# Eight products an item instead of twelve for the source part of an edge network, with a second VectorE add

## The chip, the cores and the metric

The kernel runs on one core of one Trainium2 chip. The metric is the device time of one execution in microseconds, lower is better. Before the change it is 4930.21 us, the median of three runs (4929.12 to 4936.6).

## The reference

Four graph layers follow one another on 6250 nodes with 64 features and 200000 edges. After each layer the result is added to the node features, which are then normalised. The first three layers sum rows of neighbours and multiply the sums by small matrices. The fourth is the one that this change is in; it works on every edge:

```
pair   = concat(x[src], x[dst])                # 200000 x 128
h      = relu(pair @ W1 + b1)                  # 200000 x 64
inter  = h @ W2 + b2
gate   = sigmoid(inter @ Wg + bg)
summed = segment_sum(inter * gate, src)        # 6250 x 64
x      = layernorm(x + summed / max(counts, 1))
```

`pair @ W1` is split by the kernel into a source part A = x @ W1[:64] and a destination part B = x @ W1[64:], both formed once per node. An edge then needs A[src] + B[dst].

## The kernel before

The first half of the program sorts the edges by source, counts them into an adjacency matrix and computes the first three layers. The fourth layer's edge loop starts at about 2109 us and takes the rest of the time but for some 30 us.

The edges, sorted by source, are cut into 391 groups of 512 (G = 4 blocks of 128 edges). A group whose edges have sources in two tiles of 128 nodes is worked on twice, once per tile; so there are 440 items (ITEMS), each one pair of a group and a source tile. One turn of the loop holds four items, and each engine runs its own copy of the loop:

- GpSimd (`gather_group`) fetches the rows of B for a group from the table `b_table` in HBM, by four indirect DMAs of 128 rows each (L1132), into BGT, a ring of 8 groups. Before the first of the four it waits until the group that held this slot has been used: `b_added` must have reached the number of the last item that used it (L1124 and the lines by it). Ahead of the fourth it waits for the group before to land and then raises `groups_landed`.
- SyncE loads the 512 source numbers of an item, broadcast to all partitions, into SROW (L1261).
- ScalarE (`copy_part`, L1423) copies the source tile's A, split into three bf16 parts of 64 columns side by side (192 columns), into AT.
- VectorE (`make_hot_t`, L934) compares SROW with the partition number and so makes OT, 128 x 512, one column per edge with a 1 in the row of its source.
- TensorE (`edge_rows`, L1784) multiplies: for each of the four blocks, the block of OT as stationary operand against the three parts of AT in turn, 64 columns each, accumulated in PSUM. That is twelve products an item; A[src] for the 512 edges then stands in 256 columns of one bank (6 or 7, by turns).
- VectorE (`add_b`, L943) adds these 256 columns to the gathered rows and writes the sum to BT, then raises `b_added`. Before it, it waits for `rows_ready` (TensorE) and for `groups_landed` (GpSimd).
- TensorE (`turn_rows`, L1795) transposes BT once `b_added` is there; ScalarE (`hidden`, L1432) applies bias and relu; TensorE (`interact`, L1804) multiplies by W2 and W2 Wg; ScalarE (`gate`, L1441) takes the sigmoid; VectorE (`gated`, L960) multiplies.
- VectorE (`make_hot`, L952) makes the one-hot blocks for the sum by source, TensorE (`sum_edges`, L1816) multiplies by them, VectorE (`add_sum`, L969) adds the result to the totals.

The order in each engine's queue is written out by hand, items interleaved. TensorE takes `edge_rows(i)`, `turn_rows(i-1)`, `interact(i-2)`, `sum_edges(i-3)`. VectorE takes `add_b(i-2)`, `make_hot_t(i)`, `gated(i-4)`, `add_sum(i-5)`, `make_hot(i-1)`. ScalarE takes `hidden(i-1)`, `gate(i-2)`, `copy_part(i+2)`. So three engines' waits hang on `b_added`: TensorE's transposes, GpSimd's next gather and TensorE's products two items on, which write the same bank.

Of the kernel before, what the change touches and what calls it, by code (L numbers as in the profile page):

```python
# [15 lines left out]
P = 128  # L16
NODES = 6250
EDGES = 200000
D = 64
# [69 lines left out]
G = 4  # L89
# [53 lines left out]
def build_gnn(nc, x_in, src_in, dst_in, w0, b0, u1, v1, w2l, b2l, w1, b1, w2, b2, wg, bg, out):  # L143
# [11 lines left out]
    with ExitStack() as ctx:  # L155
# [3 lines left out]
        def sem(name):  # L159
            return ctx.enter_context(nc.semaphore(name))  # L160
# [138 lines left out]
        def ring(count, size, dt):  # L299

            nonlocal at
            n = count * size * (2 if dt == F32 else 1)
            v = spare[:, at:at + n]
            at += n
            return (v.bitcast(F32) if dt == F32 else v).rearrange("p (s n) -> p s n", s=count)

        BGT = ring(RING, G * D, F32).rearrange("p s (j f) -> p s j f", j=G)
        BT = ring(4, G * D, F32)
        AT = ring(4, 3 * D, BF16)
        SROW = ring(4, G * P, BF16)  # L310
        OT = ring(2, G * P, BF16)
# [6 lines left out]
        ps = ctx.enter_context(nc.psum_tensor("ps", [P, 8, 512], F32))  # L318
# [92 lines left out]
        h_ps_ready = sem("h_ps_ready")  # L411
        rows_ready = sem("rows_ready")
        b_added = sem("b_added")
        turn_passed = sem("turn_passed")
        h_ready = sem("h_ready")
        g_ps_ready = sem("g_ps_ready")
# [47 lines left out]
        def _(e):  # L464
# [12 lines left out]
            for b in range(7):  # L477
                ins = e.tensor_scalar(part_i[:, b:b + 1], part_i[:, b:b + 1], b, 1,
                                      ALU.logical_shift_right, ALU.bitwise_and)
# [52 lines left out]
            for n, s in enumerate(plan):  # L532
# [8 lines left out]
                for half in range(halves):  # L541
# [10 lines left out]
                    def view(t, high, down):  # L552
                        if ck is None:
                            return t.rearrange("p (a t c) -> p a t c", t=2, c=1 << cj)[:, :, high, :]
                        lo, hi = min(cj, ck), max(cj, ck)
                        w = t.rearrange("p (a t b u c) -> p a t b u c", t=2, u=2, c=1 << lo,
                                        b=1 << (hi - lo - 1))
                        return w[:, :, down, :, high, :] if ck > cj else w[:, :, high, :, down, :]

                    if s["kind"] == "sign":  # L560
                        c = s["bit"] - COL_BITS
                        ins = e.tensor_scalar(b, a, sign[:, c:c + 1], None, ALU.mult)
                    else:
                        for down in ((0,) if ck is None else (0, 1)):
                            for high in (0, 1):
                                op = ALU.min if high == down else ALU.max
                                if s["unflip"]:
                                    ins = e.scalar_tensor_tensor(out=view(b, high, down), in0=view(a, 1, down),
                                                                 scalar=-1.0, in1=view(a, 0, down),
                                                                 op0=ALU.mult, op1=op)  # L570
                                else:
                                    ins = e.tensor_tensor(view(b, high, down), view(a, 0, down),  # L572
                                                          view(a, 1, down), op)
# [38 lines left out]
            w1, s1, q1, base, slot = (item_w[:, n, :] for n in range(5))  # L612
# [105 lines left out]
            with e.Fori(0, NI // HOTS // 2) as r:  # L718
                for h in range(2):
# [5 lines left out]
                    for k in range(HOTS):  # L725
                        if k % 4 == 0:
                            e.wait_ge(item_done, r * (2 * HOTS) + (h * HOTS + k + 4 + HOTS))
                        ins = e.tensor_scalar(hot_dst[:, k, :], iota_c[:], rel_col[:, bass.ds(i0 + k, 1)], None,  # L728
                                              ALU.is_equal)
# [207 lines left out]
            def add_b(i, s):  # L937

                g = e.snap(e.value_load(group_tab[0:1, bass.ds(i, 1)], min_val=0, max_val=GROUPS))  # L939
                slot = e.snap(e.value_load(slot_tab[0:1, bass.ds(i, 1)], min_val=0, max_val=RING - 1))  # L940
                e.wait_ge(rows_ready, i + 1)
                e.wait_ge(groups_landed, g)
                e.tensor_tensor(BT[:, s, :], ps[:, 6 + s % 2, 0:G * D],  # L943
                                BGT[:, bass.ds(slot, 1), :, :].rearrange("p s j f -> p (s j f)"), ALU.add
                                ).then_inc(b_added, 1)

            def make_hot(i, s, first):

# [25 lines left out]
            for i in range(8):  # L974
                if i >= 2:
                    add_b(i - 2, (i - 2) % 4)
                make_hot_t(i, i // 4, i % 4, i < 2)
                if i >= 4:
                    gated(i - 4, i % 2, i < 6)
                if i >= 5:  # L980
                    add_sum(i - 5, (i - 5) % 2)
                if i >= 1:
                    make_hot(i - 1, (i - 1) % 4, i < 5)
            with e.Fori(2, ITEMS // 4) as r:
                for s in range(4):
                    i = 4 * r + s
                    add_b(i - 2, (s + 2) % 4)
                    make_hot_t(i, r, s, False)
                    gated(i - 4, s % 2, False)
                    add_sum(i - 5, (s + 1) % 2)  # L990
                    make_hot(i - 1, (s + 3) % 4, False)
            make_hot(ITEMS - 1, (ITEMS - 1) % 4, False)
            for i in (ITEMS - 2, ITEMS - 1):
                add_b(i, i % 4)
# [490 lines left out]
        def _(e):  # L1485
# [32 lines left out]
            for k, n in enumerate(turns):  # L1518
# [7 lines left out]
                for m in range(COLS // P):  # L1526
                    if m == 0:
                        e.wait_ge(half_sorted, k + 1)
                    if m == COLS // P // 2:
                        e.wait_ge(sorted_step, stages[n])  # L1530
                    ins = e.transpose(turn_ps[:, m * P:(m + 1) * P], keys[plan[n]["src"]][:, m * P:(m + 1) * P],
                                      ident[:])
# [4 lines left out]
            for m in range(COLS // P):  # L1537
                ins = e.transpose(turn_ps[:, m * P:(m + 1) * P], keys[last % 2][:, m * P:(m + 1) * P], ident[:])
                if m % 4 == 3:
                    ins.then_inc(s_turned, 1)  # L1540
            for m in range(16):
# [3 lines left out]
                         stop=(m == 15))  # L1545
                if m % G == G - 1:
                    ins = e.matmul(ps[0:1, 4, 64:64 + NT], ones_b[:],
                                   below[:, m, WPT:WINDOWS].rearrange("p (t v) -> p t v", v=WPT)[:, :, 0],
                                   start=(m == G - 1), stop=(m == 15))
            ins.then_inc(starts_summed, 1)  # L1550
            e.wait_ge(starts_copied, 1)
            for k in range(WB):
                n = min(P, WINDOWS - k * P)
                ins = e.matmul(ps[0:n, 4, k:k + 1], starts_row[:, k * P:k * P + n], ones[0:1, 0:1], start=True,
                               stop=True)
            ins.then_inc(below_used, 1)
            for k in range(WB):
                n = min(P, WINDOWS - k * P)
                e.wait_ge(past_made, k + 1)
                for b in range(NIB):  # L1560
                    ins = e.matmul(ps[:, 4, 128 + 3 * b:131 + 3 * b], past[0:n, k % 2, b * P:(b + 1) * P],
                                   sel[0:n, k, :], start=(k == 0 and b == 0), stop=(k == WB - 1),
                                   skip_group_check=True)
# [17 lines left out]
            for b in range(ITEM_BLOCKS):  # L1581
                ins = e.matmul(ps[:, 4, 112 + b:113 + b], item_cmp[:, b * P:(b + 1) * P], ones[0:NT, 0:1],
                               start=True, stop=True)
# [6 lines left out]
            for g, (part, n, f) in enumerate(FILL_ORDER):  # L1590
# [3 lines left out]
                for b in range(4 * f, min(4 * f + 4, NIB)):  # L1594
                    ins = e.transpose(ps[:, g % 7, (b - 4 * f) * P:(b - 4 * f + 1) * P], sources[n][:, b, :], ident[:])
# [7 lines left out]
            with e.Fori(0, NI // HOTS // 2) as r:  # L1603
                e.load(packed, pack_tab[0:1, bass.ds(r * (2 * HOTS // PACK), 2 * HOTS // PACK)])
                for k in range(2 * HOTS):
# [3 lines left out]
                    if k % 8 == 0:  # L1609
# [3 lines left out]
                             start=False, stop=False, skip_group_check=True).then_inc(item_done, 1)  # L1613
# [162 lines left out]
            def edge_rows(i, s, first):  # L1776

                e.wait_ge(at_ready, i + 1)
                e.wait_ge(ot_ready, i + 1)
                if not first:  # L1780
                    e.wait_ge(b_added, i - 1)
                for j in range(G):
                    for k in range(3):
                        ins = e.matmul(ps[:, 6 + s % 2, j * D:(j + 1) * D], OT[:, s % 2, j * P:(j + 1) * P],  # L1784
                                       AT[:, s, k * D:(k + 1) * D], start=(k == 0), stop=(k == 2))
                ins.then_inc(rows_ready, 1)

            def turn_rows(i, s, first):
# [32 lines left out]
            for i in range(8):  # L1821
                edge_rows(i, i % 4, i < 2)
                if i >= 1:
                    turn_rows(i - 1, (i - 1) % 4, i < 3)
                if i >= 2:
                    interact(i - 2, i % 2, i < 4)
                if i >= 3:
                    sum_edges(i - 3, (i - 3) % 4, i < 5)
            with e.Fori(2, ITEMS // 4) as rnd:
                for s in range(4):  # L1830
                    i = 4 * rnd + s
                    edge_rows(i, s, False)
                    turn_rows(i - 1, (s + 3) % 4, False)
                    interact(i - 2, s % 2, False)
                    sum_edges(i - 3, (s + 1) % 4, False)
# [28 lines left out]
```

## Time and profile before

| | |
|---|---|
| median of three runs | 4930.21 us |
| the profiled execution | 4938.49 us |
| its span | 4936.8 us |
| TensorE busy (products) | 3793.0 us, 77% |
| VectorE busy | 2362.0 us, 48% |
| ScalarE busy | 1756.8 us, 36% |
| GpSimd busy | 1565.6 us, 32% |
| mean granted TensorE clock | 0.687 |

The profile is one execution. A row of the grouped view has the line, the engine and operation, the tiles (written <- read), the shape and the count; then the busy time and the mean of one; then the idle time of that engine just ahead of them and what ended it. "issue" is time in which the engine waited for nothing that the profile shows, "remote" an end of waiting that the profile could put down to no engine of the core. PE is TensorE's products and PEld its weight loads, DVE VectorE, ACT ScalarE, POOL GpSimd, SP SyncE.

### The profile page before, as it was taken

The numbers are of one execution on the slowest core, as the hardware profiler recorded it, in microseconds if no ns is written. First come the engines' busy times: TensorE is split into PE (matmuls) and PEld (weight loads), VectorE is DVE, ScalarE is ACT, GpSimd is POOL, SyncE is SP. The second block draws the span as 40 slices with busy tenths as digits, with TensorE's granted clock in tenths as the row PEclk, the third lists the DMA queues.
The fourth block names the chain that finished last, engine by engine and source line by source line (L and its number), as shares of the span: only waits on it lengthen the run. The fifth ranks groups of instructions, "written<-read, shape, count | busy, mean of one in ns | idle before, by whom it ended". The sixth has DMA issues, their size and how long they took to land. (4 is left out here: it accounts for less than half of the span.)

```text
span 4936.8 us, 130776 instructions
## 1 busy us (share of the span) xinstructions
PE 3793.0 (77%) x40587; PEld 3220.3 (65%) x40588; DVE 2362.0 (48%) x7074; ACT 1756.8 (36%) x3946; POOL 1565.6 (32%) x1680
## 2 busy tenths in 40 slices
PE   6872788888798989847777777777777777777776
PEld 3441344444598989847777777777777777777776
DVE  9999899999502111143333333333333333333334
ACT  7861688888400000122222222222222222222223
POOL 0000100000000000155555555555555555555552
PEclk9985899999899999955555555555555555555555
DMA  1000122222698888621111111111111111111111
GB/s 39 4 2 9 74 104 108 108 104 109 231 332 301 319 302 320 223 51 39 40 40 38 40 40 39 41 39 39 39 40 39 40 40 38 40 40 39 39 41 31
DMA packets 182945, 444.91 MB, mean 90 GB/s; under 512 B 53003, under 2 KB 111635, under 8 KB 157039
## 3 DMA queue, kind: packets, MB, share of 16 engines
q1 hardware_dynamic: 131475, 387.96, 22.9%
q0 software_dynamic: 51040, 53.55, 5.1%
q8 instruction: 106, 1.74, 0.1%
q10 hardware_dynamic: 252, 1.08, 0.1%
q14 instruction: 72, 0.59, 0.0%
HBM read 356.29 MB, written 86.12 MB: 90 GB/s over the span
## 5 line engine op out<-in xcount | busy, mean ns | idle before, releaser
L1132 POOL DMA_INDIRECT x<-b_table,gidx x1568 | 1484.2, 947 | 1263.6 <-DVE x L943 826.5
L1432 ACT ACTIVATE x<-ps,b1col 64x256 f32<-64x256 f32 x880 | 411.2, 467 | 1743.9 <-remote 1553.3
L1804 PE MATMUL ps<-w2cat,x 65*128 65x128 f32 x3520 | 855.1, 423 | 17.8 <-issue 17.4
L1816 PEld LDWEIGHTS ps<-x 128*128 128x128 f32 x3520 | 805.0, 333 | 32.3 <-issue 24.4
L1804 PEld LDWEIGHTS ps<-w2cat,x 65*128 65x128 f32 x3520 | 801.9, 332 | 31.5 <-issue 20.3
L1816 PE MATMUL ps<-x 128*128 128x65 f32 x3520 | 800.1, 404 | 28.0 <-issue 22.3
L1784 PE MATMUL ps<-x 128*128 128x64 bf16 x5280 | 468.1, 239 | 450.2 <-issue 432.1
L943 DVE TENSOR_TENSOR x<-ps,x 128x256 f32<-128x256 f32 x440 | 186.8, 425 | 1215.9 <-remote 638.2
L1784 PEld LDWEIGHTS ps<-x 128*128 128x128 bf16 x5280 | 417.7, 138 | 522.6 <-issue 521.3
L1612 PE MATMUL ps<-rows 128*128 128x448 bf16 x2272 | 614.6, 399 | 148.0 <-DVE rows L728 70.3
L1612 PEld LDWEIGHTS ps<-rows 128*128 128x128 bf16 x2272 | 328.8, 145 | 433.8 <-issue 308.8
L728 DVE TENSOR_SCALAR rows<-iota_c,x 128x448 bf16<-128x448 bf16 x2272 | 577.2, 330 | 26.0 <-PE ps L1612 24.6
L952 DVE TENSOR_SCALAR x<-iota_f,stage 128x128 f32<-128x128 f32 x1760 | 427.2, 307 | 124.9 <-issue 120.0
L1638 PE MATMUL ps<-x,rows 128*128 (+1 forms) x13230 | 411.3, 194 | 51.3 <-issue 33.1
L1638 PEld LDWEIGHTS ps<-x,rows 128*128 128x128 bf16 x13230 | 401.2, 98 | 61.5 <-issue 55.3
L1795 PE MATMUL ps<-ident,x 128*128 128x128 f32 x880 | 291.5, 435 | 182.5 <-DVE x L943 155.0
L1347 ACT ACTIVATE stage<-ps 128x448 bf16<-128x448 f32 x700 | 387.6, 557 | 116.9 <-PE ps L1612 107.0
L572 DVE TENSOR_TENSOR x<-x 128x512 f32<-128x512 f32 (+5 forms) x570 | 394.3, 750 | 16.1 <-ACT x L1308 10.5
L1331 ACT ACTIVATE ps<-zero_col 128x448 f32<-128x448 f32 x707 | 395.6, 570 | 0.0
L1638 PE MATMUL ps<-x 128*128 (+1 forms) x8820 | 274.3, 194 | 24.1 <-issue 23.9
L1638 PEld LDWEIGHTS ps<-x 128*128 128x128 bf16 x8820 | 265.8, 98 | 27.0 <-issue 26.8
L1795 PEld LDWEIGHTS ps<-ident,x 128*128 128x128 f32 x880 | 131.3, 208 | 218.3 <-issue 214.8
(272 smaller groups left out, 2509.3 us busy)
## 6 DMA issues: line engine op xcount, KB each, us to landing
rows<-adjacency SPq DMA_DIRECT2D x90, 1024.0 KB, 5.3
adjacency<-stage SPq DMA_DIRECT2D x50, 1568.0 KB, 5.2
x<-adjacency SPq DMA_DIRECT2D x60, 1024.0 KB, 5.8
x<-src_rows SPq DMA_DIRECT2D x440, 128.0 KB
rows<-adjacency SPq DMA_DIRECT2D x90, 544.0 KB, 4.8
x<-adjacency SPq DMA_DIRECT2D x60, 544.0 KB, 5.4
x<-b_table,gidx POOLq DMA_INDIRECT x1568
key_rows<-x ACTq DMA_DIRECT2D x1, 1024.0 KB, 4.4
```

Of the source, the lines that this page charges most:

```text
L572: ins = e.tensor_tensor(view(b, high, down), view(a, 0, down), view(a, 1, down), op)
L728: ins = e.tensor_scalar(hot_dst[:, k, :], iota_c[:], rel_col[:, bass.ds(i0 + k, 1)], None, ALU.is_equal)
L952: ins = e.tensor_scalar(OS[:, s, j, :], iota_f[:], src_items[:, bass.ds(G * i + j, 1)], None, ALU.is_equal)
L1132: e.indirect_dma_start(out=BGT[:, s, j, :], out_offset=None, in_=b_table, in_offset=bass.IndirectOffsetOnAxis(ap=gidx[:, u * G + j:u * G + ...
L1331: e.activation(ps[:, bank, 0:WIN], repeat(zero_col[:], WIN), ACT.Copy).then_inc(evicted, 1)
L1432: ins = e.activation(pair[:, :, h, :], ps[h * D:(h + 1) * D, u, 0:2 * P].rearrange("p (a n) -> p a n", n=P), ACT.Relu, bias=b1col[h * D:(h ...
L1612: e.matmul(psf[:, bass.ds(at_bank, WIN)], hot_src[:, k // HOTS, :, k % HOTS], hot_dst[:, k % HOTS, :], start=False, stop=False, skip_group ...
L1638: ins = e.matmul(acc_ps[:, t, :], tile_rows[n][:, c:c + P], x3[:, bass.ds(r * SLOTS + ((layer + 1) % 2 * NTP + n), 1), k * D:(k + 1) * D]. ...
L1784: ins = e.matmul(ps[:, 6 + s % 2, j * D:(j + 1) * D], OT[:, s % 2, j * P:(j + 1) * P], AT[:, s, k * D:(k + 1) * D], start=(k == 0), stop=( ...
L1795: ins = e.transpose(ps[:, s % 2, j * P:(j + 1) * P], BT[:, s, j * P:(j + 1) * P], ident[:])
L1804: ins = e.matmul(ps[:, 2 + u, j * P:(j + 1) * P], H[0:D + 1, u, j * P:(j + 1) * P], w2cat[:], start=True, stop=True)
L1816: ins = e.matmul(ps[:, 4 + u, 0:D + 1], OS[:, s, j, :], MG[:, u, j, :], start=(j == 0), stop=(j == G - 1))
```

## The change

The three bf16 parts are no longer multiplied one by one. For each block, the first product takes the first two parts together, 128 columns, and writes them side by side into 128 columns of PSUM. The second takes the third part and accumulates it on the first 64 of these columns. That makes eight products an item, and the bank is used in its full 512 columns. The sum of the two halves is left to VectorE: `add_b` adds the first half to the gathered rows as before, and then, after a wait on its own new semaphore `half_added`, a second instruction of the same size adds the second half to what the first wrote. `b_added` is raised by the second.

```diff
+        half_added = sem("half_added")
...
-                e.tensor_tensor(BT[:, s, :], ps[:, 6 + s % 2, 0:G * D],
-                                BGT[:, bass.ds(slot, 1), :, :].rearrange("p s j f -> p (s j f)"), ALU.add
-                                ).then_inc(b_added, 1)
+                both = ps[:, 6 + s % 2, :].rearrange("p (j k f) -> p j k f", j=G, k=2)
+                to = BT[:, s, :].rearrange("p (j f) -> p j f", j=G)
+                e.tensor_tensor(to, both[:, :, 0, :],
+                                BGT[:, bass.ds(slot, 1), :, :].rearrange("p s j f -> p (s j) f"), ALU.add
+                                ).then_inc(half_added, 1)
+                e.wait_ge(half_added, i + 1)
+                e.tensor_tensor(to, to, both[:, :, 1, :], ALU.add).then_inc(b_added, 1)
...
                 for j in range(G):
-                    for k in range(3):
-                        ins = e.matmul(ps[:, 6 + s % 2, j * D:(j + 1) * D], OT[:, s % 2, j * P:(j + 1) * P],
-                                       AT[:, s, k * D:(k + 1) * D], start=(k == 0), stop=(k == 2))
+                    hot = OT[:, s % 2, j * P:(j + 1) * P]
+                    e.matmul(ps[:, 6 + s % 2, j * 2 * D:(j + 1) * 2 * D], hot, AT[:, s, 0:2 * D], start=True, stop=False)
+                    ins = e.matmul(ps[:, 6 + s % 2, j * 2 * D:j * 2 * D + D], hot, AT[:, s, 2 * D:3 * D],
+                                   start=False, stop=True)
                 ins.then_inc(rows_ready, 1)
```

## Rows read from the trace of the kernel before

**Rows 1.** Page, part 2: busy tenths of TensorE and GpSimd in 40 equal slices
```profile
PE   6872788888798989847777777777777777777776
...
POOL 0000100000000000155555555555555555555552
```

**Rows 2.** Grouped by line, 2109 to 4894 us: the loop's source products and adds
```profile
L1784 PE MATMUL ps<-x 128*128 128x64 bf16 x5280 | 468.1, 239 | 450.2 <-issue 432.1 <-ACT x L1423 16.3
...
L943 DVE TENSOR_TENSOR x<-ps,x 128x256 f32<-128x256 f32 x440 | 186.8, 425 | 1215.9 <-remote 638.2 <-issue 341.5 <-PE ps L1784 234.8
L960 DVE TENSOR_TENSOR x<-x,ps 128x256 f32<-128x256 f32 x437 | 181.5, 415 | 131.1 <-ACT x L1441 96.6 <-issue 33.8
```

**Rows 3.** Waits of the whole span: us in total, times, longest us
```profile
ACT x L1432 <- remote: 1553.3, 188, 30.9
POOL x L1132 <- DVE x L943: 826.5, 194, 10.9
...
PEld ps L1784 <- issue: 521.3, 584, 16.6
...
DVE x L943 <- PE ps L1784: 234.8, 67, 6.1
```

**Rows 4.** Timeline, all engines, 3517 to 3532 us: start, us, engine, line, operation
```profile
3517.14 0.42 DVE L943 TENSOR_TENSOR x<-ps,x 128x256 f32<-128x256 f32 x1 [6.85 <-remote]
...
3518.35 0.94 POOL L1132 DMA_INDIRECT x<-b_table,gidx  x1 [3.12 <-DVE x L943]
...
3522.05 0.42 DVE L943 TENSOR_TENSOR x<-ps,x 128x256 f32<-128x256 f32 x1 [1.45 <-issue]
...
3527.09 0.94 POOL L1132 DMA_INDIRECT x<-b_table,gidx  x1 [0.30 <-issue]
3527.57 0.11 PEld L1784 LDWEIGHTS ps<-x 128*128 128x128 bf16 x1 [0.63 <-issue]
...
3528.28 0.21 PE L1784 MATMUL ps<-x 128*128 128x64 bf16 x1 [1.21 <-issue]
...
3530.64 0.42 DVE L943 TENSOR_TENSOR x<-ps,x 128x256 f32<-128x256 f32 x1 [2.56 <-PE ps L1784]
...
3531.85 0.94 POOL L1132 DMA_INDIRECT x<-b_table,gidx  x1 [3.81 <-DVE x L943]
```

**Rows 5.** Timeline of GpSimd: the loop's start, a run of one group, another start
```profile
2109.07 1.16 POOL L1132 DMA_INDIRECT x<-b_table,gidx  x1 [0.34 <-POOL gidx L1112]
...
2153.03 0.94 POOL L1132 DMA_INDIRECT x<-b_table,gidx  x1 [0.30 <-issue]
...
3282.62 0.94 POOL L1132 DMA_INDIRECT x<-b_table,gidx  x1 [0.73 <-issue]
...
3289.99 0.97 POOL L1132 DMA_INDIRECT x<-b_table,gidx  x1 [2.40 <-DVE x L943]
...
3505.56 0.94 POOL L1132 DMA_INDIRECT x<-b_table,gidx  x1 [7.64 <-DVE x L943]
```

**Rows 6.** Timeline of VectorE: two linked instructions, and adds that end cycles
```profile
2103.87 0.69 DVE L770 TENSOR_TENSOR rows<-T,x 128x512 f32<-128x512 f32 x1
2104.60 0.43 DVE L771 CAST x<-rows 128x512 bf16<-128x512 f32 x1
...
2159.83 0.42 DVE L943 TENSOR_TENSOR x<-ps,x 128x256 f32<-128x256 f32 x1 [22.33 <-remote]
...
3507.78 0.42 DVE L943 TENSOR_TENSOR x<-ps,x 128x256 f32<-128x256 f32 x1 [1.17 <-issue]
```

**Rows 7.** Busy time by stretch: start:end, length, each engine's busy us, clock, DMA
```profile
2138.00:2159.50 21.50, 0.00 (x0) 0.00 (x0) 0.00 (x0) 0.00 (x0) 12.27 (x13) 0.50 0.12 27
2159.50:4864.00 2704.50, 2072.87 (x12919) 1947.51 (x12920) 945.65 (x3448) 716.43 (x1728) 1453.74 (x1545) 0.50 0.17 40
```

**Rows 8.** Timeline of TensorE after the last gather, 4863 to 4868 us
```profile
4863.51 0.84 PE L1784 MATMUL ps<-x 128*128 128x64 bf16 x12
...
4867.94 0.84 PE L1784 MATMUL ps<-x 128*128 128x64 bf16 x12
```

## The prediction

> **What bounds the kernel now.** I read the page's slices first: GpSimd has work only in the last 23 of 40, and there at an even five tenths, beside TensorE at seven [rows 1]. That even stretch is the edge loop, 2109 to about 4906 us, 57% of the span, and the change lies in it alone. The view by stretch says that none of its engines is full: from 2159.5 to 4864 us TensorE's products are busy 2072.87 of 2704.5 us, GpSimd 1453.74, VectorE 945.65 [rows 7]. So the loop is bound by waiting. What the waiting is, the list of waits says: GpSimd waits 194 times for VectorE's add, 826.5 us in all, and ScalarE 188 times for something the profile can't name, 1553.3 us [rows 3].
>
> The timeline shows how these hang together. GpSimd gets leave from the add at 3517.14, starts a gather at 3518.35, issues eight indirect DMAs (two groups) 1.25 us apart, the last at 3527.09, and then stands until the add at 3530.64 lets it start again at 3531.85: 13.5 us for two groups [rows 4]. In the first 4 us of such a run all engines work at full pace. Then they fall to a crawl: TensorE's instructions come one at a time, 0.7 us apart (3527.57, 3528.28), in the midst of a block that has no wait in it [rows 4]. The crawl ends some 1.7 us after the last gather's record. Its end follows the gathers, not the engines' own work: after 36 DMAs issued in one run (2109.07 to 2153.03 [rows 5]) the add comes at 2159.83 [rows 6], 50.8 us after the start or 1.41 us a DMA; after eight (3505.56 [rows 5] to the add at 3517.14 [rows 4]) it comes after 11.6 us, 1.45 a DMA. From 2138 to 2159.5 us no engine but GpSimd did anything [rows 7]. What makes the crawl I can't tell from the trace. I take it as a stretch that the gathers set and that the change doesn't touch.
>
> So the loop is a cycle: gathers of two groups, crawl, its end, one add, 0.8 us until GpSimd starts again (3517.56 to 3518.35 [rows 4]). The add after the crawl is on the path. Everything that TensorE does in the crawl, or beside the gathers, is not.
>
> **The change, part by part.** *TensorE, twelve products to eight.* Twelve take 0.84 us [rows 8], one of them 0.24 [rows 2], so a pair of weight load and product follows the one before after (0.84 - 0.24)/11 = 0.055 us. That is 64 columns at 1.2 GHz (0.053), the level that a granted clock of 0.50 means [rows 7]. Four products of 128 columns and four of 64 have as many columns in all, 768, so I take no saving. If instead each pair costs 0.055 us whatever its width, four pairs fewer save 0.22 us an item; where it could show is where the add was released by these products, 67 times [rows 3]: 67 x 0.22 = 15 us at most. Below nothing isn't excluded, but the columns are the same and I see no loss. The Trainium skill (TensorE: Matmul & The Clock Gate, LDWEIGHTS) puts a weight load at its columns over 1.2 GHz, 107 ns for 128, whatever the product's width; by that, as an estimate, four loads fewer would save 0.43 us an item, 29 us over the 67 adds. Twelve such loads would take 1.28 us and the row has twelve pairs in 0.84 [rows 8], so here the trace disagrees.
>
> *VectorE, a second add.* It has the shape of the first (425 ns) and the operands of L960, one from SBUF and one strided from PSUM (415 ns) [rows 2]. It waits for the first by a semaphore; two linked instructions of VectorE stand 0.04 us apart (2103.87 + 0.69 to 2104.60 [rows 6]). So `b_added` comes 0.42 + 0.04 = 0.46 us later. No row shows an add that reads half a PSUM bank in strides beside gathered rows, but both neighbours are within 10 ns of one another, so the price is firm: 0.455 to 0.465. Behind it in VectorE's queue stand L934 (OT), `gated`, `add_sum` and `make_hot`. Nothing waits for these at once in free flow: VectorE is busy 945.65 of 2704.5 us [rows 7], and after the last gather TensorE goes from one item to the next in 4.43 us (4863.51 to 4867.94 [rows 8]) without waiting for the adds, which then take 0.46 of slack. That cover is gone at the end of each crawl.
>
> There 0.46 us goes straight onto the cycle. GpSimd's 194 waits for L943 [rows 3] are 194 times 0.46 us. In some cycles a group belongs to two items and two adds follow one another before GpSimd is let go; such a stall is near 7.7 us long instead of 3.1 to 3.8 (7.64 [rows 5], 3.12 and 3.81 [rows 4]). I count 38 of 7 us and more on GpSimd's timeline, so 38 more adds on the path. (194 + 38) x 0.46 = 107 us. Least: the 67 adds that TensorE's products released aren't lengthened in sum, 232 - 67 = 165, times 0.46 less the 15 above: 61 us.
>
> *The step of the crawl.* VectorE's own instructions are held in it too. Where the earlier add of the cycle starts 2.22 us after GpSimd's restart (3505.56 [rows 5], 3507.78 [rows 6]), the add after the crawl starts at 11.58 (3517.14); where it starts at 3.70 (3522.05), that is at 12.29 (3530.64) [rows 4]. Counted so over the 166 cycles of eight DMAs, 92 are early and 74 late, with the border near 3.25 us and 0.6 us between the two. Now 0.46 us more stands on VectorE ahead of the crawl. 17 cycles lie between 2.7 and 3.25 and go over the border: 17 x 0.6 = 10 us. Of the 74 late ones I let half lose one step of 0.6 more: 22 us. Bounds: none, and a whole step of 0.7 us at each of the 232.
>
> *GpSimd's second group.* It needs the earlier add of the cycle. That ended at 3522.47 (4.12 after the restart) and would end at 4.58; with the 0.8 us of restart the fifth DMA could go at 5.4 instead of 5.0. Since the crawl follows from 1.41 us a DMA (four take 5.64), a fifth DMA that is 0.4 late doesn't move its end: nothing. If that fails, see the last rival.
>
> Sum: 107 + 32 = 139 us. On the profiled execution's 4938.5 (span 4936.8) that is 5077; on the median, 4930.2, it is 5069. I say **5070 us**, with 4990 (61 more) to 5200 (232 x (0.46 + 0.7) = 269 more) as this case's own range.
>
> **The rivals.** *The crawl goes by instructions, and fewer shorten it: faster.* TensorE's weight loads of these products stood 521.3 us in "issue", 584 times [rows 3]: that is the crawl, in its steps. If the end of the crawl is the moment at which TensorE has got through its instructions, a third fewer of them takes a third of it, 174 us, and 107 go to the add: 67 us gained, 4863 us. It decides as soon as the gain per cycle passes 0.46 us, one step of 0.7. For it: the crawl stands almost always in this block. Against it: 36 DMAs, eight, and four (3282.62 to an add that let GpSimd go on at 3289.99 [rows 5]) end it in proportion to the DMAs.
>
> *The add is hidden anyway.* If what ends last after the crawl is the gathered rows themselves or ScalarE's late start, 0.46 us disappears in it: 4930. Against it: GpSimd starts 0.8 us after the add, and nothing else is due.
>
> *The second add falls into the crawl.* If it is held for a step or two, `b_added` misses the second group and runs fall apart into single groups. Such a run exists: 3282.62 to 3289.99, 7.37 us for one group [rows 5]; with 0.46 that is 7.83 us. The loop now takes 2704.5 us for some 384 groups [rows 7], 7.04 each. 384 x 0.79 = 303 us more, 5233 us.
>
> **How the numbers follow.** A measurement of this kernel can tell about 0.2% from no change, 10 us. The forecast gets 66%, the crawl by instructions 15%, the hidden add 8%, the runs of one group 11%. So faster 15%, within 0.2% 8%, slower 77%. For eight in ten I reach from 4880, which takes in the hidden add and the faster case where its saving is small, to 5220, short of most of the runs of one group.
>
> **What would show it.** L943 as two adds of 0.42 us, 0.46 from start to start, 880 instead of 440; the block of `edge_rows` still 0.84 us; GpSimd's stalls 3.6 to 4.3 us where they are 3.1 to 3.8, and near 8.6 where 7.7, still about 200 of them and mostly after eight DMAs; the after-crawl add still 11.6 or 12.2 us after GpSimd's restart. I am wrong if the runs between GpSimd's stalls change their length, or if the crawl ends earlier than 11.3 us after the start of eight gathers: then it depends on what the other engines do.

## The result and the profile after

The changed kernel takes 4957.67 us in the median of ten runs (4941.19 to 4974.2), the kernel before 4930.18 in ten runs beside them. The ratio is 1.0055, with a 95% interval of 1.0038 to 1.0072: slower by 27 us, some 0.55%. The forecast was slower by 139. The profiled execution took 4955.64 us (span 4953.9), 17 more than that of before.

The grouped view of the kernel after, 2109 to 4910 us, with the same columns as [rows 2]:

```profile
L1789 PE MATMUL ps<-x 128*128 128x128 bf16 x1760 | 348.5, 298 | 25.5 <-issue 25.5
L1790 PE MATMUL ps<-x 128*128 128x64 bf16 x1760 | 324.9, 257 | 6.3 <-issue 6.2
...
L946 DVE TENSOR_TENSOR x<-ps,x 128x256 f32<-128x256 f32 x439 | 186.4, 425 | 1298.8 <-remote 846.0 <-issue 393.2 <-PE ps L1790 57.1
L950 DVE TENSOR_TENSOR x<-x,ps 128x256 f32<-128x256 f32 x439 | 184.8, 421 | 15.1
L965 DVE TENSOR_TENSOR x<-x,ps 128x256 f32<-128x256 f32 x436 | 180.5, 414 | 122.0 <-ACT x L1446 79.1 <-issue 40.9
```

The second add (L950) costs 421 ns and stands 15.1 us in all (0.03 us each) behind the first, as forecast. What I had not forecast stands in the products' lines: [rows 2] has 432.1 us of "issue" ahead of L1784, and the two lines that replace it have 31.7 together.

The waits of the kernel after, us in total, times, longest:

```profile
ACT x L1437 <- remote: 1470.3, 181, 23.9
DVE x L946 <- remote: 846.0, 149, 16.3
POOL x L1137 <- DVE x L950: 817.1, 190, 10.8
...
PEld ps L1801 <- issue: 755.6, 313, 16.8
...
DVE x L946 <- PE ps L1790: 57.1, 17, 5.1
...
PEld ps L1789 <- issue: 26.5, 8, 16.8
```

GpSimd's waits for the add (L1137) are as many and as long as in [rows 3], 817.1 us against 826.5, although each now has a second add in it. TensorE's wait in the crawl moved from the source products to the transposes behind them (L1801, 755.6 us). In the kernel before, the transposes' line was

```profile
PEld ps L1795 <- issue: 214.8, 243, 22.6
```

And the add was released by products 17 times instead of 67. The timeline shows one cycle of eight gathers of the kernel after (start, us, engine, line, operation):

```profile
2970.75 0.42 DVE L965 TENSOR_TENSOR x<-x,ps 128x256 f32<-128x256 f32 x1 [0.16 <-ACT x L1446]
...
2971.13 0.94 POOL L1137 DMA_INDIRECT x<-b_table,gidx  x1 [3.51 <-DVE x L950]
...
2974.34 0.42 DVE L946 TENSOR_TENSOR x<-ps,x 128x256 f32<-128x256 f32 x1 [1.63 <-issue]
...
2974.80 0.42 DVE L950 TENSOR_TENSOR x<-x,ps 128x256 f32<-128x256 f32 x1
...
2978.92 0.25 PEld L1789 LDWEIGHTS ps<-x 128*128 128x128 bf16 x1
...
2979.71 0.26 PE L1790 MATMUL ps<-x 128*128 128x64 bf16 x1
2979.87 0.94 POOL L1137 DMA_INDIRECT x<-b_table,gidx  x1 [0.30 <-issue]
2982.57 0.95 ACT L1437 ACTIVATE x<-ps,b1col 64x256 f32<-64x256 f32 x2 [8.59 <-remote]
2982.78 0.42 DVE L946 TENSOR_TENSOR x<-ps,x 128x256 f32<-128x256 f32 x1 [4.92 <-remote]
2983.24 0.42 DVE L950 TENSOR_TENSOR x<-x,ps 128x256 f32<-128x256 f32 x1
...
2984.44 0.94 POOL L1137 DMA_INDIRECT x<-b_table,gidx  x1 [3.63 <-DVE x L950]
```

The eight products are through in one go, from 2978.92 to 2979.97, before the engines stand still; ScalarE comes free at 2982.57, 11.44 us after GpSimd's restart at 2971.13, and the add follows 0.21 later. Beside it a late cycle of the kernel before, the one of [rows 4] that starts at 3518.35, between the rows shown there:

```profile
3518.45 0.42 DVE L960 TENSOR_TENSOR x<-x,ps 128x256 f32<-128x256 f32 x1 [0.62 <-ACT x L1441]
...
3528.97 0.11 PEld L1784 LDWEIGHTS ps<-x 128*128 128x128 bf16 x1 [1.30 <-issue]
3529.66 0.43 PE L1784 MATMUL ps<-x 128*128 128x64 bf16 x5 [1.17 <-issue]
...
3529.81 0.95 ACT L1432 ACTIVATE x<-ps,b1col 64x256 f32<-64x256 f32 x2 [8.55 <-remote]
```

ScalarE comes free after the same time, 3529.81 - 3518.35 = 11.46 us. But products are still left over, and the add comes only at 3530.64 [rows 4], 0.83 us behind ScalarE. So a cycle's length has two parts: the end of the crawl, and what is left over between it and the add. I took both parts from the timelines of all cycles of eight gathers with one add in the stall, as means in us from GpSimd's restart. "Earlier add" is the one in the midst of the gathers:

| kernel | cycles | earlier add | of them after 3.25 | ScalarE free | the add | left over | add to restart | whole cycle |
|---|---|---|---|---|---|---|---|---|
| before | 132 | 2.87 | 51 | 11.51 | 11.90 | 0.39 | 1.21 | 13.11 |
| after | 120 | 2.76 | 3 | 11.44 | 11.49 | 0.05 | 1.66 | 13.15 |
| `twelve_two_adds` | 129 | 2.76 | 0 | 11.51 | 11.65 | 0.13 | 1.66 | 13.31 |
| `half_wait` | 130 | 3.04 | 46 | 11.49 | 12.03 | 0.55 | 1.21 | 13.24 |
| `eight_one_add` | 125 | 2.86 | 45 | 11.44 | 11.77 | 0.33 | 1.21 | 12.98 |
| `two_parts` | 123 | 2.88 | 49 | 11.45 | 11.76 | 0.31 | 1.21 | 12.97 |

From before to after the add's way to GpSimd's restart grew by 0.45 us, and the left-over time shrank by 0.34. The late cycles, of which I expected more, are gone. They are what was left over for the most part: in the kernel before, the 81 early cycles leave 0.21 us and the 51 late ones 0.69, in the kernel after 116 early ones leave 0.01. GpSimd's stalls in these cycles, which were to grow, are 3.40 us in the mean before and 3.41 after. A run of gathers ends in this table at a pause of more than 0.6 us. With the cut at 2 us it is 138 cycles before and 125 after, 53 and 7 of them late, and 0.46 and 0.12 us left over: the same picture.

### The profile page after: what moved, and what is told of

The parts are those of the page before. It is cut to its first block, busy times and chain, and to the rows that moved or that the text cites. A ratio compares the mean times of both kernels' runs of the same rounds, so it can differ in the third digit from the quotient of the medians.

```text
span 4953.9 us, 127696 instructions
## 1 busy us (share of the span) xinstructions
PE 3705.9 (75%) x38827; PEld 3181.0 (64%) x38828; DVE 2526.1 (51%) x7514; ACT 1766.2 (36%) x3946; POOL 1566.5 (32%) x1680
## 4 chain that ended last, share of the span: by engine, by line
PE 28%; DVE 19%; another core or an unknown queue 18%; issue 16%; DVEq 10%; ACT 5%; ACTq 2%; DMA 1%; POOL 0%; SPq 0%; PEldq 0%; POOLq 0%
PE ps L1643 13%; DVE x L573 8%; PE ps L1617 7%; DVE rows L729 4%; DVEq L940 3%; DVEq L941 3%; PE ps L1810 2%; PE ps L1822 2%; DVE x L957 2%; PE ps L1801 2%; DVE x L946 2%; DVEq L970 2%; ACTq L1425 1%; ACT x L1437 1%
## 5 line engine op out<-in xcount | busy, mean ns | idle before, releaser
L1137 POOL DMA_INDIRECT x<-b_table,gidx x1568 | 1485.6, 947 | 1279.0 <-DVE x L950 817.1
L1810 PE MATMUL ps<-w2cat,x 65*128 65x128 f32 x3520 | 848.4, 422 | 18.9 <-issue 15.1
L1801 PE MATMUL ps<-ident,x 128*128 128x128 f32 x880 | 291.3, 435 | 695.4 <-DVE x L950 493.2
L1801 PEld LDWEIGHTS ps<-ident,x 128*128 128x128 f32 x880 | 131.9, 209 | 756.4 <-issue 755.6
L957 DVE TENSOR_SCALAR x<-iota_f,stage 128x128 f32<-128x128 f32 x1760 | 394.9, 296 | 21.5 <-issue 13.5
L1789 PE MATMUL ps<-x 128*128 128x128 bf16 x1760 | 348.5, 298 | 25.5 <-issue 25.5
L1790 PE MATMUL ps<-x 128*128 128x64 bf16 x1760 | 324.9, 257 | 6.3 <-issue 6.2
L1789 PEld LDWEIGHTS ps<-x 128*128 128x128 bf16 x1760 | 304.0, 173 | 26.6 <-issue 26.5
```

The lines of the kernel that those rows point to most:

```text
L957: ins = e.tensor_scalar(OS[:, s, j, :], iota_f[:], src_items[:, bass.ds(G * i + j, 1)], None, ALU.is_equal)
L1137: e.indirect_dma_start(out=BGT[:, s, j, :], out_offset=None, in_=b_table, in_offset=bass.IndirectOffsetOnAxis(ap=gidx[:, u * G + j:u * G + ...
L1789: e.matmul(ps[:, 6 + s % 2, j * 2 * D:(j + 1) * 2 * D], hot, AT[:, s, 0:2 * D], start=True, stop=False)
L1801: ins = e.transpose(ps[:, s % 2, j * P:(j + 1) * P], BT[:, s, j * P:(j + 1) * P], ident[:])
L1810: ins = e.matmul(ps[:, 2 + u, j * P:(j + 1) * P], H[0:D + 1, u, j * P:(j + 1) * P], w2cat[:], start=True, stop=True)
```

## The experiments

The first four kernels take the two halves of the change apart.

**Twelve products and two adds** (`twelve_two_adds`). The products are those of before in width and number, the adds those of after:

```diff
-                    e.matmul(ps[:, 6 + s % 2, j * 2 * D:(j + 1) * 2 * D], hot, AT[:, s, 0:2 * D], start=True, stop=False)
-                    ins = e.matmul(ps[:, 6 + s % 2, j * 2 * D:j * 2 * D + D], hot, AT[:, s, 2 * D:3 * D],
-                                   start=False, stop=True)
+                    c = j * 2 * D
+                    e.matmul(ps[:, 6 + s % 2, c:c + D], hot, AT[:, s, 0:D], start=True, stop=False)
+                    e.matmul(ps[:, 6 + s % 2, c:c + D], hot, AT[:, s, 2 * D:3 * D], start=False, stop=True)
+                    ins = e.matmul(ps[:, 6 + s % 2, c + D:c + 2 * D], hot, AT[:, s, D:2 * D], start=True, stop=True)
```

> The second add alone: twelve products of 64 columns as before, the second part into columns of its own, and the two adds of the changed kernel. Theory A (two terms that nearly cancel: the second add costs 0.46 us at each of about 220 releases of GpSimd, some 100 us, and the eight products give back some 75 us since their block no longer runs into the crawl's steps): 5030 to 5070 us, TensorE's loads of these products in issue for 500 us as before. Rival B (the products change nothing, the second add is for the most part hidden): as the changed kernel, 4957 us.

Measured: 4977.88 us beside 4934.55, ratio 1.0094 (1.0081 to 1.0107). The second add alone costs 43 us, less than half of the 107, and the eight products then give back 0.3 to 0.4%, some 16 to 20 us. The waits of this kernel:

```profile
POOL x L1137 <- DVE x L950: 854.7, 196, 10.7
...
PEld ps L1790 <- issue: 178.2, 198, 16.7
PEld ps L1792 <- issue: 167.6, 196, 2.0
PEld ps L1791 <- issue: 156.4, 186, 2.0
```

The steps of the crawl are back in the products, 502 us over three lines as against 521.3 in [rows 3]. Yet the late cycles stay away (0 of 129 in the table). So it is the second add that removed them, not the products. The expectation had the two terms that nearly cancel, but both too large.

**Eight products and one add** (`eight_one_add`), the other half:

```diff
-                                ).then_inc(half_added, 1)
-                e.wait_ge(half_added, i + 1)
-                e.tensor_tensor(to, to, both[:, :, 1, :], ALU.add).then_inc(b_added, 1)
+                                ).then_inc(b_added, 1)
```

> The eight products alone: the changed kernel without its second add, so the second of the three parts is left out of the sum. Theory A: the changed kernel less about 100 us, 4850 to 4870 us, GpSimd's stalls near 3.0 us, the add after the crawl at 11.5 us in nearly all cycles. Rival B: as the kernel before, 4930 us.

Measured: 4927.27 beside 4934.55, ratio 0.9986 (0.9976 to 0.9995), 7 us faster. Its waits:

```profile
POOL x L1135 <- DVE x L946: 775.0, 183, 9.8
...
PEld ps L1787 <- issue: 27.7, 12, 16.6
```

The steps in the products are gone here too (27.7 us), and the time hardly follows: ScalarE comes free at 11.44 instead of 11.51, and the late cycles are there as before (45 of 125). The 75 us that the expectation gave to the products aren't there; the rival's 4930 us is what came. From this kernel to the one after is the price of the second add with eight products: 0.7%, 30 to 35 us.

**Two parts of three** (`two_parts`) and **one part** (`one_part`): before, with fewer products of the old width.

```diff
-                    for k in range(3):
+                    for k in range(2):
...
-                                       AT[:, s, k * D:(k + 1) * D], start=(k == 0), stop=(k == 2))
+                                       AT[:, s, k * D:(k + 1) * D], start=(k == 0), stop=(k == 1))
```

> The kernel before with two of the three bf16 parts: eight products of 64 columns and one add; the third part is left out of the sum. Theory A, where the number of products counts and not their columns: as eight_one_add within 10 us, 4850 to 4870. If the columns count, 0.21 us an item less on TensorE, up to 90 us below eight_one_add. Rival B: 4930 us.

Measured: 4920.14, ratio 0.9975 (0.9963 to 0.9987), 14 us faster. Eight narrow products do the same as eight of mixed width: in the table the two kernels are within 0.02 us. What little there is goes by the number of instructions as far as the cycles tell; the intervals of the two times overlap, so a few microseconds for the columns aren't excluded.

`one_part` has 1 and 0 in place of 2 and 1 in this diff.

> The kernel before with one of the three parts: four products of 64 columns, one add; two parts are left out. Theory A as a threshold (the block has to fit into what TensorE has room for when the crawl sets in): no more than two_parts, 4850 to 4870 us. Rival C (every product less shortens the crawl by its steps): as much again as from twelve to eight, some 75 us below two_parts, 4785 us.

Measured: 5012.03, ratio 1.0157 (1.0139 to 1.0176). Neither theory had that: the least work of all is the slowest of these kernels. Its timeline:

```profile
3000.97 0.94 POOL L1132 DMA_INDIRECT x<-b_table,gidx  x1 [3.19 <-DVE x L943]
...
3003.57 0.42 DVE L943 TENSOR_TENSOR x<-ps,x 128x256 f32<-128x256 f32 x1 [1.15 <-issue]
...
3009.78 0.94 POOL L1132 DMA_INDIRECT x<-b_table,gidx  x1 [0.30 <-issue]
3010.23 0.42 DVE L943 TENSOR_TENSOR x<-ps,x 128x256 f32<-128x256 f32 x1 [4.39 <-issue]
...
3011.44 0.94 POOL L1132 DMA_INDIRECT x<-b_table,gidx  x1 [0.71 <-issue]
```

The second add of the cycle gets through while GpSimd still issues (3010.23, after the restart at 3000.97), GpSimd goes on after a pause of 0.71 us, and the run grows to twelve gathers. The runs no longer have one length. Between stalls of more than 2 us there are 68 runs of twelve and 77 of eight, where before had 7 and 172. From restart to restart a run of twelve takes 1.82 us a gather here, one of eight 1.78; those of eight in the kernel before take 1.75. That is where the time goes; why a run of twelve costs more a gather than one of eight I can't show. It does show that less work in the crawl isn't simply less time, and that its end isn't set by the gathers alone: in 49 of this kernel's 76 cycles of eight ScalarE came free between 8.5 and 10.8 us after the restart.

**The half wait** (`half_wait`) tests the reading of the table. If the late cycles vanish because GpSimd restarts 0.46 us later, an earlier restart must bring them back. In the kernel after, GpSimd waits for the first add alone, which is the one that reads the gathered rows:

```diff
-                    e.wait_ge(b_added, used)
+                    e.wait_ge(half_added, used)
```

> The changed kernel with one wait altered: GpSimd's gather waits for the first of the two adds (the one that reads the gathered rows) and no longer for the second. Theory A (revised: of the second add only what delays GpSimd's restart costs, and TensorE's transposes and VectorE's own chain have cover from ScalarE's gate): it gives back what the second add cost, 43 us by the run with twelve products and two adds, so 4910 to 4930 us, GpSimd's stalls 0.46 us shorter than in the changed kernel. Rival B (the cost is in TensorE's wait for the sum): 4950 to 4960 us, as the changed kernel. Rival C (an earlier restart moves the next add past the border of the crawl's steps again): GpSimd's stalls 3.1 and 3.7 us in two kinds as before the change, the time between.

Measured: 4966.49 beside 4933.02, ratio 1.0066 (1.0054 to 1.0078). The 0.46 us were taken off the path, and nothing was gained. The waits:

```profile
POOL x L1137 <- DVE x L946: 842.3, 203, 10.3
...
PE ps L1801 <- DVE x L950: 522.2, 193, 8.0
...
DVE x L946 <- PE ps L1790: 130.4, 43, 4.8
```

GpSimd stands longer than in the kernel after (842.3 against 817.1 us), and the add is released by the products 43 times instead of 17. In the table the restart is back at 1.21, 46 of 130 cycles are late again and the left-over time is 0.55: what the earlier restart saves it loses behind the crawl. Rival C had said so of the late cycles, but expected the time between the two kernels and early stalls of 3.1 us; they are 3.39. For the late cycles are only about half of the loss. They leave 0.71 us, and the 85 early ones leave 0.43, where those of the kernel after leave 0.01. TensorE's transposes still wait for the second add here, and that ends 0.46 us later behind the restart than in the kernel after. So rival B may have the other half; no run separates the two.

**Half of the gathers** (`half_gathers`, `after_half_gathers`) asks whether the gathers make the crawl. Two of the four gathers of a group are left out, in the kernel before and in the kernel after:

```diff
-                for j in range(G):
-                    if j == G - 1 and (not first or s >= GLAG):
-                        e.wait_ge(b_landed[(s - GLAG) % RING], 16 * G * (rnd + (s >= GLAG)))
+                for j in range(G // 2):
+                    if j == G // 2 - 1 and (not first or s >= GLAG):
+                        e.wait_ge(b_landed[(s - GLAG) % RING], 8 * G * (rnd + (s >= GLAG)))
```

> The kernel before with two of the four gathers of each group left out, so half of the gathered rows are whatever lay there. Theory A: the crawl follows from the number of gathers; a run of four gathers (two groups) lasts 5 us and its backlog 0.6 us, so the items go at TensorE's pace of 4.43 us and the loop takes some 1950 to 2100 us: 4130 to 4300 us. Rival B (the crawl is set by the items' own work): the loop keeps its 6.3 us an item, 4930 us.

> The changed kernel with two of the four gathers of each group left out, to stand beside half_gathers (4107 us; the same rows left out). Theory A (the second add is paid where GpSimd is let go, the products give back only what the crawl took): with little crawl the add is paid in full at the stalls that are left. 243 of GpSimd's waits in half_gathers were for the add, 0.46 us each: 4107 + 100 = about 4200 us, or less where the gathers' landing ends last. Rival B (the change acts through the crawl alone): 4107 us within 15.

Measured, one run each: 4107.15 us, a little under the range of theory A, and 4115.24 us, which the rival of the second expectation had. Some 826 us of the kernel before hang on the other half of the gathers. Busy time from 2159.5 to 4000 us (columns as in [rows 7]), first of `half_gathers`, then of `after_half_gathers`:

```profile
2159.50:4000.00 1840.50, 1840.50 (x12477) 1840.50 (x12477) 903.30 (x3327) 701.34 (x1663) 707.90 (x753) 0.50 0.19 43
```

```profile
2159.50:4000.00 1840.50, 1840.50 (x10813) 1840.50 (x10813) 1039.93 (x3741) 701.84 (x1664) 715.31 (x755) 0.50 0.19 43
```

TensorE is busy the whole 1840.50 us in both; here it is the bound. An item has 30 products with the twelve and 26 with the eight, so both get through 416 items in this stretch, one in 4.43 us. Eight products save nothing over twelve; their columns are the same. The Trainium skill (TensorE: Matmul & The Clock Gate, LDWEIGHTS) prices a weight load by its columns alone; by that, as an estimate that lets every load stand by itself, 1760 loads fewer of 107 ns would be 188 us. This pair of runs shows no gain.

**Paced gathers.** If gathers that follow one another too fast make the crawl, slower issue must remove it. Ahead of each gather GpSimd copies some columns of integers that nobody reads; `paced240` is the kernel before with

```diff
+                    if again or u or j:
+                        e.wait_ge(paced, g * G + j)
+                        e.sem_inc(pace_passed, 1)
+                    e.tensor_copy(idle_cols[:, 0:240], dst_pad[:, 0:240]).then_inc(paced, 1)
                     e.indirect_dma_start(
```

and `paced16`, `paced112` and `paced360` differ in the number of columns; `after_paced240` has it in the kernel after.

> The same with a copy of 16 columns, less time on GpSimd, some 1.5 us from gather to gather. Theory A: still above 1.41, so no crawl and less time than with 112 columns: 1568 x 1.5 = 2350, some 4550 to 4600 us. Rival B: no gain, 4930 us or more.

> The kernel before with a copy of 128 x 112 numbers on GpSimd ahead of each of its 1568 gathers, so that these go out some 1.6 us apart instead of 1.25. Theory A (the crawl is a backlog of the gathers, which need 1.41 us each): the backlog never forms, the crawl goes, and the loop takes what GpSimd needs, 1568 x 1.6 = 2510 us instead of 2750: 4700 us. Rival B (the crawl comes from something else, or every gather holds the engines for as long whenever it goes out): no gain, GpSimd's extra 0.35 us per gather adds up to 550 us: 4930 to 5400 us.

> The kernel before with a copy of 128 x 240 numbers on GpSimd ahead of each gather, some 1.55 us from gather to gather (1.43 with 112 columns, which took 4883 us). Theory A (backlog at 1.41 us a gather, which the loads of the source numbers make somewhat more): the crawl all but goes, GpSimd bounds the loop: 1568 x 1.55 = 2430 us instead of 2750, 4640 to 4700 us. Rival B (the pace only lengthens the runs): 4850 to 4900 us.

> The same with 360 columns, some 1.65 us from gather to gather. Theory A: no crawl, 1568 x 1.65 = 2590 us, 4780 to 4820 us, more than with 240 columns. If 240 columns still leave a backlog, this one is the faster of the two.

> The changed kernel with the pace of paced240. Theory A: where the loop is bound by GpSimd's pace and not by the cycle of crawl and release, the second add lies beside it and the change makes no difference: as paced240 within 0.3%. Rival B (the second add is on the path of every item): 440 x 0.46 = 200 us above paced240.

| columns | from gather to gather | time | ratio to before | interval |
|---|---|---|---|---|
| none | 1.25 us | 4933.02 and 4940.06 beside these | 1 | |
| 16 | 1.34 | 4956.04 | 1.0036 | 1.002 to 1.0052 |
| 112 | 1.43 | 4882.82 | 0.9888 | 0.9869 to 0.9908 |
| 240 | 1.53 | 4600.93 | 0.9312 | 0.9296 to 0.9327 |
| 360 | 1.63 | 4751.74 | 0.9622 | 0.9606 to 0.9638 |
| 240, kernel after | 1.53 | 4600.93 | 0.9318 | 0.9302 to 0.9333 |

GpSimd's timeline in `paced240`, what VectorE waits for most, and the busy time from 2159.5 to 4500 us:

```profile
2999.87 0.97 POOL L1139 DMA_INDIRECT x<-b_table,gidx  x1 [0.17 <-POOL idle_cols L1138]
3000.85 0.39 POOL L1138 COPY idle_cols<-dst_pad 128x240 int32<-128x240 int32 x1
3001.41 0.97 POOL L1139 DMA_INDIRECT x<-b_table,gidx  x1 [0.17 <-POOL idle_cols L1138]
```

```profile
DVE x L946 <- POOLq L1134: 813.6, 274, 7.3
```

```profile
2159.50:4500.00 2340.50, 1926.49 (x12666) 1882.28 (x12663) 1046.81 (x3378) 710.74 (x1688) 2046.12 (x3016) 0.50 0.19 45
```

The direction is turned round: GpSimd hardly waits for the add any more, VectorE waits for the gathers to land. In the same stretch TensorE gets through 12666 instructions, of which the kernel before has 11159. The crawl isn't wholly gone at 1.53 us: ScalarE's waits that the profile can't name are 602.9 us there, against 1553.3 in [rows 3]; at 1.63 us the list has none. A pitch of 1.34 or 1.43 us leaves 167 and 120 of the waits for the add, of 194; theory A missed in both, and the pitch itself came out shorter than expected. At 1.63 GpSimd issues nearly all of the 1568 gathers at one even pace, and is itself the bound: 1568 times 0.10 us more than at 1.53 is 157 us, and 151 were measured. And where GpSimd no longer waits for the add, the change is worth nothing in either direction: 4600.93 us with it and without it.

## Why the prediction was wrong

**The direction held, the size did not**: 27 us instead of 139.

*The step that failed is "the step of the crawl"*, +32 us. I took the earlier add's time from GpSimd's restart, found that late adds make late cycles, and moved the add by 0.46 us. But that time counts from the restart, and the restart moves by the same 0.46, since it hangs on `b_added`. What matters is how far the chain from add to add moves. It moved by less: 4.09 us from the add after the crawl to the next one before, 4.42 in the kernel after, 0.33 more. Part of the 0.46 goes into VectorE's wait for ScalarE's gate: it is 0.62 us ahead of L960 in the cycle of before (3518.45) and 0.16 ahead of L965 in that of after (2970.75), and 0.27 and 0.13 in the mean of the table's cycles. It stands in one kind of cycle alone. Where the earlier add came within 2.75 us of the restart there is no such wait, and its time stayed (2.42 us in 72 cycles before, 2.35 in 47 after). Where it came later, the wait fell from 0.58 to 0.22 us, and the add came at 3.02 us instead of 3.42 (73 and 60 cycles). So the earlier add came 0.11 us *earlier* after the restart in the mean, no more than three of them beyond the border of 3.25, and the late cycles went. The term has the other sign: with twelve products -0.26 us a cycle (0.39 to 0.13 left over), some -34 us over 129 cycles where I had +32; with eight -0.34. In `half_wait`, where the restart comes earlier again, the late cycles are back; that they are the whole of what is left over there is not shown. What I called the border is only an observation, here as there: why an add beyond 3.25 us finds work left over behind the crawl no run shows.

*The add on the path, 107 us.* Its price came in every cycle (1.21 to 1.66 us from the add to the restart), and 232 was about the right count: 190 waits, and 28 cycles of eight with two adds in the stall. These paid twice (0.43 us from add to add, 0.46 from the last add to the restart), but their first add came 0.51 us earlier, so that the stall grew from 7.73 to 8.10 only. I summed the price without what it sets off. Where only it was changed, the whole came to 43 us: 129 cycles by 0.20 us are 26, 30 cycles with two adds by 0.44 are 13.

*TensorE's products, no saving.* Right for the columns, as the pair with half the gathers shows. Missed was that eight products are through where twelve were caught in the crawl's steps; the crawl's end is 0.07 us earlier and less is left over. That was the 16 to 20 us between `twelve_two_adds` and the kernel after; without the second add it is 7 to 14.

*The crawl set by the gathers.* Held for this change: ScalarE comes free within 11.44 to 11.51 us of the restart in six kernels, whatever is done to products and adds. It doesn't hold in general, as `one_part` shows.

*The rivals.* "Fewer instructions shorten it" has the right cause for the 7 to 20 us and was some ten times too large (174 us). "Hidden anyway" came nearest in size, by another way than it said: the add isn't hidden, it is paid and given back. Runs of one group did not become the rule: between stalls of more than 2 us there are 15 of four gathers instead of 11, and what else ends after four gathers is a pause of 0.6 to 2 us. In the profiled execution the sum nearly closes without them: 120 cycles by 0.04 us and 28 by 0.37 are 15 us, and the spans differ by 17. But before had 132 and 34 such cycles, and the runs of other lengths aren't in this sum. Why the mixture of runs moves is open, and so are the other 10 us of the 27 in the medians.

## What to carry to other kernels

When a delay is put on a cycle, move every time that is counted from a point of that cycle together with the point, and ask which chain in it keeps its pace; a delay ahead of a burst can be given back behind it. A cycle in which all engines stop together should be asked first what sets it: the two halves of this change were worth +43 us and some -16 to -20, the pace of the gathers 339 (4940.06, the kernel before beside these runs, less 4600.93). A producer that runs ahead and then waits can be too fast, and a few tenths of a microsecond between its DMAs are a cheap thing to try.

## What was not expected of the hardware

Indirect gathers of 128 rows that GpSimd issues every 1.25 us bring the other engines almost to a stop, although all DMA engines together are busy 0.17 of the time [rows 7]; the same gathers every 1.53 us make the kernel 6.9% faster. Most of that gain lies between 1.43 (1.1%) and 1.53 us, near the 1.41 to 1.45 us a gather after which the crawl ended. I take it that a backlog of gathers holds the other engines' instructions or data up until it is drained; that is argued from these numbers, and which part of the chip holds them no run shows.
